# Second half of the first convolution one segment up, and the copies of y's low part issued by ScalarE

**Profiler page.** One profiled execution on the slowest core, in us unless ns is written; L12 is line 12 of the kernel. 1 busy time (PEld: TensorE's weight loads), 2 busy tenths in 40 slices (PEclk: granted clock), 3 DMA queues, 4 the chain that ended last, 5 costly groups with the idle time before them and its releaser, 6 DMA issues.

```text
span 3985.1 us, 117066 instructions
## 1 busy us (share of the span) xinstructions
PE 3771.0 (95%) x53664; PEld 1178.9 (30%) x53664; DVE 2270.9 (57%) x2068; ACT 1899.2 (48%) x1807; POOL 737.9 (19%) x266
## 2 busy tenths in 40 slices
PE   6999999999999999999999999999999999999997
PEld 1323233323333232232322233322323233223332
DVE  3555555555565565555555555655555555555553
ACT  3444444444455454444444444444444444444542
POOL 2211121121121121112111211211112112111210
PEclk8999999999999999999999999999999999999998
DMA  6888887888888888888888888888878788888874
GB/s 189 250 235 236 241 258 232 246 251 244 240 257 246 241 261 238 236 241 253 239 239 240 249 238 244 254 239 239 241 235 253 232 242 248 243 234 248 260 240 137
DMA packets 175446, 955.13 MB, mean 240 GB/s; under 512 B 42224, under 2 KB 42864, under 8 KB 75888
## 3 DMA queue, kind: packets, MB, share of 16 engines
q1 hardware_dynamic: 174960, 947.64, 79.9%
HBM read 406.41 MB, written 135.27 MB: 136 GB/s over the span
## 4 chain that ended last, share of the span: by engine, by line
PE 52%; DMA 23%; SPq 14%; ACT 9%; issue 1%; DVE 0%
PE banks L220 30%; DMA yb<-y_low 21%; PE banks L259 13%; PE banks L312 9%; SPq L152 7%; SPq L153 6%; ACT ya L377 3%; ACT hid L372 3%; ACT yb L381 3%; DMA c_turned<-c_sb 2%; ACT c_sb L386 0%; SPq L157 0%; SPq L158 0%; DMA x_sb<-xs 0%; DVE y_low L427 0%
## 5 line engine op out<-in xcount | busy, mean ns | idle before, releaser
L372 ACT ACTIVATE hid<-banks,mix_bias 128x1024 f32<-128x1024 f32 x1032 | 1150.7, 1115 | 1166.3 <-PE banks L312 1165.9
L422 DVE TENSOR_SCALAR hid<-banks,mix_bias 128x1024 f32<-128x1024 f32 x1032 | 1318.0, 1277 | 638.7 <-PE banks L312 638.7
L220 PE MATMUL banks<-x_sb,conv 64*32 64x510 f32 (+1 forms) x18576 | 1446.4, 594 | 9.3 <-DMA x_sb<-xs 8.0
L205 POOL TENSOR_SCALAR xr_sb<-xr_sb,x_bias_at 128x1024 f32<-128x1024 f32 x258 | 730.7, 2844 | 3161.6 <-DMA xr_sb<-xr 3161.6
L259 PE MATMUL banks<-hid,mix 128*32 128x512 f32 x8256 | 959.7, 606 | 0.0
L220 PE MATMUL banks<-c_sb,conv 64*32 64x510 f32 (+1 forms) x6192 | 727.0, 598 | 25.1 <-DMA c_turned<-c_sb 21.1
L220 PE MATMUL banks<-c_turned,conv 64*32 64x510 f32 (+1 forms) x6192 | 726.9, 598 | 0.0
L220 PE MATMUL banks<-x_turned,conv 64*32 64x510 f32 (+1 forms) x6192 | 718.6, 592 | 0.0
L427 DVE TENSOR_TENSOR y_low<-banks,ya 128x1024 fp32r<-128x1024 f32 x258 | 316.0, 1225 | 588.1 <-ACT ya L377 588.1
L434 DVE SCALAR_TENSOR_TENSOR x_sb<-banks,x_keep,xr_sb 128x512 f32<-128x512 f32 x516 | 386.3, 749 | 234.9 <-PE banks L259 224.5
L220 PEld LDWEIGHTS banks<-x_sb,conv 64*32 64x32 f32 x18576 | 394.7, 106 | 391.9 <-issue 343.1
(11 more groups left out here) (16 smaller groups left out, 816.7 us busy)
## 6 DMA issues: line engine op xcount, KB each, us to landing
x_sb<-xs SPq DMA_DIRECT2D x258, 1024.0 KB, 11.2
xr_sb<-xr SPq DMA_DIRECT2D x129, 1024.0 KB, 7.8
x_turned<-x_sb SPq DMA_DIRECT2D x516, 256.0 KB, 4.0
c_turned<-c_sb SPq DMA_DIRECT2D x516, 256.0 KB, 4.0
out<-out_sb SPq DMA_DIRECT2D x129, 1024.0 KB, 9.3
ya<-y_low SPq DMA_DIRECT2D x516, 128.0 KB, 6.7
yb<-y_low SPq DMA_DIRECT2D x516, 128.0 KB, 7.1
conv<-conv_w SPq DMA_DIRECT2D x2, 96.0 KB, 3.1
```

What stands on the lines that cost most here:

```text
L205: nc.gpsimd.tensor_scalar(xr_sb[n % 2][:, k::2, :], xr_sb[n % 2][:, k::2, :], x1_bias_at[:, 2 * n + k:2 * n + k + 1], None, ALU.add).then_ ...
L220: return nc.tensor.matmul(to[:, :, w], weights[rows, tap, :], src[:, :, r], start=(step == 0), stop=(step == 2))
L372: nc.scalar.activation(hid[m % HID_RING][:, 0:2, :], banks[:, 2 * pair:2 * pair + 2, :], ACT.Relu, bias=mix1_bias[:, 0:1]).then_inc(relu_a ...
L422: nc.vector.tensor_scalar(hid[m % HID_RING][:, 2:4, :], banks[:, 2 * pair:2 * pair + 2, :], mix1_bias[:, 0:1], 0.0, ALU.add, ALU.max).then ...
```

**Timings so far.**

- median of 3 runs: 4007.68 us (4002.12 to 4011.89)
- profiled execution, own time: 3986.92 us
- profiled execution, span: 3985.1 us
- mean granted TensorE clock: 0.988 of full speed
- TensorE busy: 3771.0 us (95%)
- VectorE busy: 2270.9 us (57%)
- ScalarE busy: 1899.2 us (48%)
- GpSimd busy: 737.9 us (19%)
- DMA moved: 955.13 MB, 240 GB/s
- queue q1, share of 16 DMA engines: 79.9%

**Task.**

```python
# layer 0
y = conv3x3(x, conv_w)                                            # no bias, padding 1
h = relu(einsum('bchw,kc->bkhw', y, w1) + b1[None, :, None, None])   # 16 -> 128 channels
x = x + einsum('bkhw,ck->bchw', h, w2) + b2[None, :, None, None]     # 128 -> 16 channels
# layer 1
out = relu(conv3x3(x, c1_w) + c1_b)
return conv3x3(out, c2_w) + c2_b + x
```

**Change tried.** Three things are moved. On TensorE the second half of the first convolution (`conv0_(1, ...)`) goes from segment 4 to segment 3, and the second half of `conv2_` from segment 3 to segment 4; ScalarE's and VectorE's work on them moves with them. The eight copies of y's low part are no longer issued by SyncE but by ScalarE on its own DMA queue, four after the relu of hidden product 4 and four after that of 5. SyncE waits for both halves of the first convolution before it loads the two halves of the next x together, and stores the output behind them. VectorE has one more wait (`out_ready`) ahead of the first update of a block.

```diff
--- before.py
+++ after.py
@@ -146,12 +146,6 @@
             def store(n):
                 sp.dma_start(out[bass.ds(n * P, P), :], out_sb[:].rearrange("p s w -> p (s w)")).then_inc(stored, 16)
 
-            def copy_low(n):
-                for c in range(4):
-                    first, second = slice(QUAD * c, QUAD * c + CH), slice(QUAD * c + CH, QUAD * (c + 1))
-                    sp.dma_start(ya[n % 2][second].bitcast(f32), y_low[first].bitcast(f32)).then_inc(y_copied, 16)
-                    sp.dma_start(yb[n % 2][first].bitcast(f32), y_low[second].bitcast(f32)).then_inc(y_copied, 16)
-
             def turn(here, to, after, done):
                 for part in even_duos:
                     sp.dma_start(to[part], here[part]).then_inc(done, 16)
@@ -165,18 +159,12 @@
                     if exists(n):
                         load_xr(n)
                 if exists(n + 1):
-                    sp.wait_ge(conv0_done, 2 * n + 1)
-                    load_x(n + 1, 0)
+                    sp.wait_ge(conv0_done, 2 * n + 2)
+                    for q in range(2):
+                        load_x(n + 1, q)
                 if exists(n - 4):
                     sp.wait_ge(out_ready, 2 * (n - 4) + 2)
                     store(n - 4)
-                if exists(n):
-                    if exists(n + 1):
-                        sp.wait_ge(conv0_done, 2 * n + 2)
-                        load_x(n + 1, 1)
-                    sp.wait_ge(y_lo, 2 * n + 2)
-                    sp.wait_ge(y_hi_b, 2 * n + 2)
-                    copy_low(n)
                 if exists(n - 2):
                     sp.wait_ge(c1_ready, 2 * (n - 2) + 2)
                     turn(c1_sb[n % 2], c1_turned[n % 2], c1_turned[(n + 1) % 2], c1_copied)
@@ -270,11 +258,11 @@
                 if i == 2 and exists(n):
                     pe.wait_ge(y_hi, 2 * n + 1)
                     pe.wait_ge(y_lo, 2 * n + 1)
-                if i == 3 and exists(n - 4):
-                    pe.wait_ge(out_ready, 2 * (n - 4) + 2)
-                if i == 4 and exists(n):
+                if i == 3 and exists(n):
                     pe.wait_ge(y_hi, 2 * n + 2)
                     pe.wait_ge(y_lo, 2 * n + 2)
+                if i == 4 and exists(n - 4):
+                    pe.wait_ge(out_ready, 2 * (n - 4) + 2)
                 if i == 5 and exists(n - 1):
                     pe.wait_ge(x1_ready, 4 * (n - 1) + 2)
                 if i == 6 and exists(n - 2):
@@ -324,16 +312,16 @@
                     pe.wait_ge(x_loaded[0], 16 * n + 16)
                     conv0_(0, seg_pair(2))
                 hidden(n, 2)
+                if exists(n):
+                    before_segment(n, 3)
+                    pe.wait_ge(x_loaded[1], 16 * n + 16)
+                    conv0_(1, seg_pair(3))
+                hidden(n, 3)
                 if exists(n - 4):
-                    before_segment(n, 3)
+                    before_segment(n, 4)
                     if exists(n - 3):
                         pe.wait_ge(c1_copied, TURN * (n - 2))
-                    conv2_(n - 4, 1, seg_pair(3))
-                hidden(n, 3)
-                if exists(n):
-                    before_segment(n, 4)
-                    pe.wait_ge(x_loaded[1], 16 * n + 16)
-                    conv0_(1, seg_pair(4))
+                    conv2_(n - 4, 1, seg_pair(4))
                 hidden(n, 4)
                 if exists(n - 1):
                     before_segment(n, 5)
@@ -381,6 +369,11 @@
                 nc.scalar.copy(yb[n % 2][:, 2 * q:2 * q + 2, :], ya[n % 2][:, 2 * q:2 * q + 2, :].bitcast(f32)
                                ).then_inc(y_hi_b, 1)
 
+            def copy_low(n, c):
+                first, second = slice(QUAD * c, QUAD * c + CH), slice(QUAD * c + CH, QUAD * (c + 1))
+                nc.scalar.dma_start(ya[n % 2][second].bitcast(f32), y_low[first].bitcast(f32)).then_inc(y_copied, 16)
+                nc.scalar.dma_start(yb[n % 2][first].bitcast(f32), y_low[second].bitcast(f32)).then_inc(y_copied, 16)
+
             def relu_c1(n, k, pair):
                 act.wait_ge(conv1_done, 2 * n + k + 1)
                 nc.scalar.activation(c1_sb[n % 2][:, 2 * k:2 * k + 2, :], banks[:, 2 * pair:2 * pair + 2, :], ACT.Relu,
@@ -393,13 +386,21 @@
                 relu_hidden(n, 2)
                 if exists(n):
                     high_b(n, 0)
+                if exists(n):
+                    high(n, 1, seg_pair(3))
                 relu_hidden(n, 3)
                 if exists(n):
-                    high(n, 1, seg_pair(4))
+                    high_b(n, 1)
                 relu_hidden(n, 4)
                 if exists(n):
-                    high_b(n, 1)
+                    act.wait_ge(y_lo, 2 * n + 2)
+                    act.wait_ge(y_hi_b, 2 * n + 2)
+                    for c in range(2):
+                        copy_low(n, c)
                 relu_hidden(n, 5)
+                if exists(n):
+                    for c in range(2, 4):
+                        copy_low(n, c)
                 if exists(n - 2):
                     relu_c1(n - 2, 0, seg_pair(6))
                 relu_hidden(n, 6)
@@ -429,6 +430,8 @@
 
             def add_update(n, j, pair):
                 q, k = j // 2, j % 2
+                if j == 0 and exists(n - X1_RING):
+                    dve.wait_ge(out_ready, 2 * (n - X1_RING) + 2)
                 dve.wait_ge(upd_done, STRIPES * n + j + 1)
                 dve.wait_ge(xb_ready, 2 * n + k + 1)
                 nc.vector.scalar_tensor_tensor(x1_sb[n % X1_RING][:, 2 * k + q, :], banks[:, 2 * pair + k, :],
@@ -451,11 +454,11 @@
                 if exists(n):
                     low(n, 0, seg_pair(2))
                 relu_hidden(n, 2)
+                if exists(n):
+                    low(n, 1, seg_pair(3))
+                relu_hidden(n, 3)
                 if exists(n - 4):
-                    add_x1(n - 4, 1, seg_pair(3))
-                relu_hidden(n, 3)
-                if exists(n):
-                    low(n, 1, seg_pair(4))
+                    add_x1(n - 4, 1, seg_pair(4))
                 relu_hidden(n, 4)
                 if exists(n - 1):
                     add_update(n - 1, 0, seg_pair(5))
```

**Effect.** Slower: a run takes 2.8% more time than it did.

The changed kernel takes 4118.69 us (median of 4 runs, 4103.97 to 4134.05), the kernel before 4004.9 us beside it. The ratio is 1.0283, with a 95% interval of 1.0236 to 1.0330: slower. The profiled execution took 4109.52 us, with a span of 4107.7 us.

A forecast was written before the change was run, and what follows sets the result against it. TensorE bounds the kernel, busy 3771.0 of 3985.1 us. Copy waits of 160.5 less 13.5 at the start give 147 us, less 15 to 20; 4007.7 less 130 is 3878, with a little from c_turned 3875 us (3840 to 3955).

The forecast's parts named there:

- The step that failed first: Copies of y's low part, off the shared queue with half the bytes gone: last lands in 5 us, not 9.03 us.
- The step that failed second: ScalarE between relus: eight issues of 0.59 us a block; next relu ends near 2016.9, product needs it at 2017.2.
- The rival of the prediction: ScalarE issues cost about twice as much, relus slip, TensorE loses 1.5 us a block net: about 4200 us; slower 0.13.
- 15 to 20 us had been left for late copies: TensorE's wait at line 312: allowance, out of 147 us to be won, for blocks whose copy is still late.
- The wait for the turned copies of c1: TensorE's 21.1 us before c_turned: a little comes back, since its reader comes a segment later.

**Why the prediction was wrong.**

The prediction was 3875 us (3840 to 3955) and the kernel took 4118.7 us. The change consists of two halves with opposite effects, and the prediction took both for gains.

**The main cause.** Issuing the copies of y's low part from ScalarE on its own queue costs 291 us. With the segments moved as in the change but SyncE issuing the copies on its single queue behind the store, the kernel takes 3827.7 us, against 4118.7 us with ScalarE's issues. The move of the segments wins 170 us on the kernel before (3997.4 us beside it). In the old order of segments ScalarE's issues cost 79 us (4076.3 us): the move, a gain by itself, makes them dearer. (The 4118.7 us come from another session, where the kernel before took 7.5 us more; so much is uncertain in the 291.)

How the 291 us divide is seen from runs with a second output tile, which frees the next block's sum from the last store:

| issuer of the copies | one output tile | two output tiles | store to landing, one tile |
|---|---|---|---|
| SyncE, one queue | 3827.7 | 3833.3 | 8.3 us |
| ScalarE, own queue (the change) | 4118.7 | 4001.4 | 12.6 us |
| GpSimd, own queue | 4304.9 | 3972.2 | 14.2 us |

- About 117 us is the late store. In the change the first copy leaves 0.64 us ahead of the 1 MB store, and the store lands in 12.6 us; behind the store on the same queue the copies leave it at 8.3 us. With a quarter of the bytes in ScalarE's copies it landed in 8.5 us. On ScalarE's queue in the old order, where the first copy left 5.1 us behind the store, it took 9.5 us: what makes it late is the queue together with the new order. VectorE's sum of the next output half needs the only output tile and waited 517.5 us in all for it; TensorE waited behind VectorE, 77 us of it filed as "issue" and 29 us as VectorE's relu.
- About 168 us is left with two tiles (4001.4 less 3833.3), of which TensorE's waits for ScalarE's late relus show 149.0 us. An issue took 0.6 to 0.7 us in the median, but up to 3.4 us, and the eight of a block took 8.0 us of ScalarE's time. With a quarter of the bytes and the same eight issues they took 5.7 us and TensorE's waits fell to 5.4 us: in these places it is not the number of issues that costs but the long ones among them. GpSimd's issues, which delay no relu, left 5.0 us of such waits. They did not make the kernel fast: with two tiles it took 139 us more than with SyncE's issues, and TensorE waited 143.8 us for the copies. So no run shows what ScalarE's queue would cost if no relu were late.

**The step that failed first** was that the copies gain by no longer standing behind some 3 MB of loads and stores on one queue: the last of a block was to land in 5 us, and nothing else was to change. It landed in 5.5 us (7.3 before), but the number is near by luck, for the queue is not the reason: from SyncE's single queue, with the segments moved, it landed in 4.9 us, and from ScalarE's queue in the old order in 7.5 us. The other side of the exchange, the store that now moves beside the copies, was put at nothing and cost 117 us. That a reader waits for that store, and three segments after its issue where it was four, can be read from the two kernels: the second half of the last convolution goes one segment down, while the next first half stays in segment 7.

**The step that failed second** was "I count no new TensorE wait there", worked out from eight issues of 0.59 us, 609 us in all, and a relu that would end 0.3 us ahead of its reader. The issues took 1026 us in all, 0.99 us each. In the kernel before SyncE's already took 0.68 us in the mean, single ones up to 2.1 us, where they delayed no relu; on ScalarE a margin of 0.3 us could not carry them. They grew with the move and not with the engine: from SyncE, with the segments moved, they took 1042 us, from ScalarE in the old order 738 us. The rival of the prediction, issues of twice the length and relus behind them, named this mechanism at 1.5 us a block; the waits on ScalarE were 141.4 us, 1.1 us a block over 129.

**What held.** The wait for the copies fell from 160.5 to 24.1 us, 15.6 us of it at the start, where 15 to 20 us had been left for late copies. That is in part because TensorE comes late for other reasons: with two output tiles the wait is 53.4 us. The wait for the turned copies of c1, whose reader comes a segment later, fell from 21.1 to 11.5 us, as said. The run with SyncE's issues shows that neither needed a second queue: there 50.2 and 11.5 us of them are left. From the first issue to the last landing a block's copies take 12.6 us there and 12.2 us before, so the gain is that they start a segment earlier, not that they are faster.

**Queues, as runs and notes show them.** With copies on another queue leaving within 1.2 us of it, the store landed in 12.6 and 14.2 us, against 8.3 us with the copies behind it on its own queue. The Trainium skill, page "DMA: Bandwidth & Descriptors", section "Queues, rings and completion order", says that each DMA engine takes turns between the queue rows that have work for it. The late store agrees with it. The same page, "Issuing engines are not separate DMA queues", says that issuing from several engines "will only save the time on the sequencer it takes to initiate the DMA". The landings of the copies agree for ScalarE (6.9 and 6.6 us from SyncE, 6.5 and 6.9 us from ScalarE), while GpSimd's took longer, 8.8 and 9.4 us. That the initiation is usually small beside the transfer, as it adds, does not carry here: it is paid by an engine whose next relu TensorE waits for.

**What to carry to other kernels.**

Before a transfer is given a queue of its own, ask which transfers of the first queue it will now run beside and who waits for them; a second buffer for that reader, or leaving all on one queue in the order of need, can be worth more than the queue. An issue from SyncE or ScalarE costs its engine time that differs with the place: 0.7 us in the mean in the old order, 1.0 us in the new one, and 0.7 us there again with a quarter of the bytes (GpSimd's stayed near 0.5 us). So it belongs on an engine whose next instruction nobody waits for, and its cost is read from the sum and the longest issues at the place where they will stand, not from a median elsewhere. And a change of two halves should be timed as two, and together: here one half alone won 4.1%, the other alone lost 2.2%, and together they lost 2.8%.

**What the runs showed of the hardware.**

TensorE's granted clock fell after some waits and so made them dearer. In the kernel with GpSimd's issues TensorE stood 3.85 us before a hidden product that started at 2004.83, and most of the update after it ran at the lower clock. Windows of that kernel (from:to, us, busy of PE, PEld, DVE, ACT and POOL, granted clock, DMA share, GB/s):

```profile
2005.90:2008.50 2.60, 2.52 (x12) 0.59 (x16) 1.21 (x2) 0.83 (x1) 0.00 (x0) 0.50 0.51 184
2008.50:2011.10 2.60, 2.60 (x28) 0.60 (x20) 0.75 (x1) 0.00 (x0) 0.00 (x0) 0.89 0.01 3
2011.10:2014.50 3.40, 3.40 (x64) 1.10 (x60) 1.94 (x2) 1.11 (x1) 0.00 (x0) 1.00 0.42 77
```

A granted clock of 0.50 is 1.2 GHz of 2.4 GHz. The 32 matmuls of the update took 5.15 us in place of 3.64 us. Not every wait does this: after the 0.83 us before the hidden product at 1439.14 in the changed kernel the clock stayed at 1.00 and the update took 3.64 us. TensorE's busy time rises with such stretches: 3903.2 us in this kernel, 3802.3 us in the changed one, 3771.0 us before and 3747.9 us with the segments moved alone, for the same 53664 matmuls; 127 of the 155 us between the first and the last are in the updates. So a microsecond of wait less can be worth more than a microsecond: with the segments moved alone the span of the profiled execution fell by 144 us, of which the waits for the copies are 110, those for c_turned 10, and shorter busy time 23 us.
